# A graph layer on one core: the new x stored from a ring in the second aggregation, its deviation kept for the last stage, and half of the rounding constants made by GpSimd

### What does this kernel compute?

```python
xn = _layernorm(x, axis=-1)
x = x + _L0_gnn_ref(xn, edge_index, ...) + _L0_mix_ref(xn[None], ...)[0]
x = x + _L0_ffn_ref(_layernorm(x, axis=-1)[None], L0_ffn_weight)[0]

# the end of _L0_gnn_ref
h = gcn_conv(h, W2, b2, src, dst, N)
h = layer_norm(h, gamma2, beta2)
return jax.nn.gelu(h + residual, approximate=False)

# _L0_ffn_ref
x_amax = jnp.max(jnp.abs(x2d))
x_scale = FP8_MAX / jnp.maximum(x_amax, 1e-12)
x_fp8 = jnp.clip(x2d * x_scale, -FP8_MAX, FP8_MAX).astype(jnp.float8_e4m3fn)
...
res = jnp.matmul(x_fp8.astype(jnp.float32), w_fp8.astype(jnp.float32).T)
out = res * (1.0 / x_scale * (1.0 / w_scale))
```

### What does the change do?

In the second aggregation the new x of a tile goes to one of two small buffers (`newbuf`, which takes the place of the old `dev`), from which ScalarE's queue stores it; VectorE waits for the store of two tiles before. The deviation from the mean is written to the large buffer (`xdev`), and the last stage scales it with no bias. As before, ScalarE issues the loads of x and mix of a tile once the new x of two tiles before is made; they now stand behind its store. In the last stage GpSimd makes the rounding constants of the odd tiles, between its accumulating stores, VectorE those of the even tiles, and VectorE takes exponents two tiles ahead instead of one. The row mask is applied before the wait for the last spread. Some semaphores of early stages are merged, with the same events waited for.

```diff
@@ ScalarE, second aggregation
-                with act.Fori(0, T // 2) as i:
+                def x_and_mix(t, b):
+                    one = bass.ds(t, 1)
+                    act.dma_start(xbuf[:, b], x_t[one].rearrange("t p n -> (t p) n")).then_inc(conv2_xu[b], 16)
+                    act.dma_start(mixbuf[:, b], mix_dram[one].rearrange("t p n -> (t p) n")).then_inc(conv2_xu[b], 16)
+
+                def gelu2(t, b):
+                    act.wait_ge(conv2_pre, t + 1)
+                    act.activation(zbuf[:, b], zbuf[:, b], ACT.Gelu).then_inc(conv2_gelu, 1)
+
+                def keep(t, b):
+                    act.wait_ge(conv2_new, t + 3)
+                    act.dma_start(out_t[bass.ds(t, 1)].rearrange("t p n -> (t p) n"), newbuf[:, b]).then_inc(conv2_kept[b], 16)
+
+                for b in range(2):
+                    x_and_mix(b, b)
+                with act.Fori(0, LOOPS) as i:
                     for b in range(2):
                         t = i * 2 + b
-                        one = bass.ds(t, 1)
-                        act.wait_ge(conv2_new, t + 1)
-                        act.dma_start(xbuf[:, b], ...).then_inc(conv2_xu[b], 16)
-                        act.dma_start(mixbuf[:, b], ...).then_inc(conv2_xu[b], 16)
-                        act.wait_ge(conv2_pre, t + 1)
-                        act.activation(zbuf[:, b], zbuf[:, b], ACT.Gelu).then_inc(conv2_gelu, 1)
+                        gelu2(t, b)
+                        keep(t, b)
+                        x_and_mix(t + 2, b)
+                gelu2(T - 2, 0)
+                keep(T - 2, 0)
+                gelu2(T - 1, 1)
+                keep(T - 1, 1)
@@ SyncE
                 load_counts(sp, flag, conv2_c, conv2_low, conv2_agg)
-                for t in range(T):
-                    sp.wait_ge(conv2_new, t + 3)
-                    sp.dma_start(out_t[t], xnew[:, t]).then_inc(conv2_kept, 16)
@@ VectorE, second aggregation
-                    new = xnew[:, one, :].rearrange("p t n -> p (t n)")
+                    new = newbuf[:, b]
+                    dev = xdev[:, one, :].rearrange("p t n -> p (t n)")
                     dve.wait_ge(conv2_gelu, t + 1)
                     dve.wait_ge(conv2_sum, t + 1)
+                    dve.wait_ge(conv2_kept[b], i * 16 + 16)
                     dve.tensor_tensor(new, mixbuf[:, b], zbuf[:, b], ALU.add).then_inc(conv2_new, 1)
...
-                    dve.tensor_scalar(dev[:, b], new, nag[:, b, 0:1], None, ALU.subtract).then_inc(conv2_dev, 1)
+                    dve.tensor_scalar(dev, new, nag[:, b, 0:1], None, ALU.subtract).then_inc(conv2_dev, 1)
@@ GpSimd, last stage
-                pool.wait_ge(conv2_kept, 16 * T)
+                for b in range(2):
+                    pool.wait_ge(conv2_kept[b], 16 * (T // 2) + 16)
+                def rounding(t):
+                    pool.wait_ge(ffn_q, t + 1)
+                    pool.tensor_scalar(qpow[:, t % NQB], qpow[:, t % NQB], 2.0 ** -6, 1.5 * 2.0 ** 20, ALU.max, ALU.mult
+                                       ).then_inc(ffn_pow[t % 2], 1)
+
+                rounding(1)
+                rounding(3)
                 for t in range(T):
+                    if t % 2 == 1 and t + 4 < T:
+                        rounding(t + 4)
                     pool.wait_ge(ffn_o, t + 1)
                     pool.dma_start(out_t[t], obuf[:, t % NOB], accum_op=ALU.add).then_inc(ffn_out[t % NOB], 16)
@@ VectorE, last stage
+                link(dve.tensor_tensor(namax[:], namax[:], rowmask[:], ALU.mult))
                 dve.wait_ge(conv2_nrstd, T)
-                link(dve.tensor_tensor(nshown[:], nrstd[:], rowmask[:], ALU.mult))
-                link(dve.tensor_tensor(namax[:], namax[:], nshown[:], ALU.mult))
+                link(dve.tensor_tensor(namax[:], namax[:], nrstd[:], ALU.mult))
...
+                link(dve.tensor_scalar(qscale, nrstd[:], c(TMP2), FP8_MAX, ALU.mult, ALU.mult))
+
                 link(dve.tensor_scalar(c(X_SC), c(TMP2), FP8_MAX, None, ALU.mult))
-
-                link(dve.tensor_scalar(qscale, nrstd[:], c(X_SC), None, ALU.mult))
-                link(dve.scalar_tensor_tensor(out=qshift, in0=nmean[:], scalar=-1.0, in1=qscale,
-                                              op0=ALU.mult, op1=ALU.mult))
...
                 def rounding(t):
-                    dve.wait_ge(ffn_q, t * 2 + 1)
+                    dve.wait_ge(ffn_q, t + 1)
                     dve.tensor_scalar(qpow[:, t % NQB], qpow[:, t % NQB], 2.0 ** -6, 1.5 * 2.0 ** 20, ALU.max, ALU.mult
-                                      ).then_inc(ffn_q, 1)
+                                      ).then_inc(ffn_pow[t % 2], 1)
...
                 def add_big(t):
-                    dve.wait_ge(ffn_q, t * 2 + 2)
+                    dve.wait_ge(ffn_pow[t % 2], t // 2 + 1)
...
                 exponent(0)
                 rounding(0)
+                exponent(1)
                 for t in range(T):
                     add_big(t)
-                    if t + 1 < T:
-                        exponent(t + 1)
+                    if t + 2 < T:
+                        exponent(t + 2)
                     rounded(t)
-                    if t + 1 < T:
+                    if t % 2 == 1 and t + 1 < T:
                         rounding(t + 1)
@@ ScalarE, last stage
-                    act.activation(q32[:, t % NQB], xnew[:, t], ACT.Identity, bias=qshift[:, t:t + 1],
-                                   scale=qscale[:, t:t + 1]).then_inc(ffn_scaled, 1)
+                    act.activation(q32[:, t % NQB], xdev[:, t], ACT.Copy, scale=qscale[:, t:t + 1]).then_inc(ffn_scaled, 1)
...
-                act.wait_ge(ffn_setup, 9)
+                act.wait_ge(ffn_setup, 7)
                 for t in range(3):
                     scaled(t)
-                act.wait_ge(ffn_setup, 12)
+                act.wait_ge(ffn_setup, 11)
```

More of the change, by code:

```diff
@@ L181, in gps_layer_kernel @@
         y2 = regionA[:, :].bitcast(F16).rearrange("p (t h n) -> p t h n", t=T, h=2)
-        xnew = regionB[:, :].rearrange("p (t n) -> p t n", t=T)
+        xdev = regionB[:, :].rearrange("p (t n) -> p t n", t=T)
         def z32(at, n):
@@ L254, in gps_layer_kernel @@
         wsem = [sem(f"weight_loaded{i}") for i in range(7)]
-        rows_loaded = sem("rows_loaded")
-        mixrows_loaded = sem("mix_rows_loaded")
-        cols_loaded = sem("bias_columns_loaded")
+        rows_loaded = sem("rows_and_then_bias_of_mix_loaded")
+        mixrows_loaded = sem("mix_rows_and_then_last_weight_loaded")
+        cols_loaded = sem("bias_columns_and_then_w2_loaded")
         last_loaded = sem("last_destinations_loaded")
         prep_const = sem("prep_constants")
-        prep_zeroed = sem("prep_zeroed")
         prep_found = sem("prep_block_and_then_chunks_found")
@@ L311, in _ @@
             def _(pool):
[L312 to L315, removed]
+                pool.memset(ident[:], 0.0).then_inc(prep_const, 1)
+                pool.memset(ident16[:], 0.0).then_inc(prep_const, 1)
+                pool.memset(identb[:], 0.0).then_inc(prep_const, 1)
+                pool.memset(rowmask[:], 1.0).then_inc(prep_const, 1)
                 pool.iota(thr[:], pattern=[[WIN, QW]], base=0, channel_multiplier=WIN * QW,
@@ L318, in _ @@
                 pool.memset(half[:], -0.5).then_inc(prep_const, 1)
-                pool.wait_ge(prep_zeroed, 4)
+                pool.wait_ge(prep_const, 6)
                 for t in (ident, ident16, identb):
@@ L329, in _ @@
                 pool.memset(ones16[:], 1.0).then_inc(prep_const, 1)
-                pool.wait_ge(prep_const, 9)
+                pool.wait_ge(prep_const, 13)
                 pool.wait_ge(prep_found, 1)
@@ L347, in _ @@
             def _(pe):
-                pe.wait_ge(prep_const, 9)
+                pe.wait_ge(prep_const, 13)
                 for j in range(3 * K):
@@ L434, in _ @@
                 link(dve.tensor_copy(blocks_f, blocks_i))
-                dve.wait_ge(prep_const, 9)
+                dve.wait_ge(prep_const, 13)
                 link(dve.tensor_scalar(behind, blocks_f, thr[:, 0:1], None, ALU.is_lt, ALU.add,
@@ L751, in gps_layer_kernel @@
         att_acc = sem("att_columns_added")
-        att_zero = sem("att_zeroed")
         att_col = sem("att_column_sums")
@@ L902, in gps_layer_kernel @@
         w2raw, wfraw, wtmp, wpow = (late_weight(i) for i in range(4))
-        w2_loaded = sem("w2_loaded")
-        wf_loaded = sem("last_weight_loaded")
         hbuf = pair_of(4864)
@@ L927, in gps_layer_kernel @@
         xnbuf = pair_of(6912)
-        dev = pair_of(7936)
+        newbuf = pair_of(7936)
         onesq2 = z32(10880, P)
         bvoall = z32(11264, D)
-        conv2_bv = sem("conv2_bias_of_mix_loaded")
         ffn_ones = sem("ffn_block_of_ones_ready")
@@ L943, in gps_layer_kernel @@
         conv2_mix = sem("conv2_mix_steps")
-        conv2_kept = sem("conv2_new_x_stored")
+        conv2_kept = [sem(f"conv2_new_x_stored{b}") for b in range(2)]
         conv2_pre = sem("conv2_z_with_residual")
```

(46 more changed lines are left out.)

### What did one profiled run look like?

The page is one execution under the profiler, slowest core; times in us unless marked ns, Lnnn a source line. Parts: engine busy times, 40 slices in busy tenths (PEclk is TensorE's granted clock), DMA queues, the critical chain, the costliest instruction groups (busy, mean ns, idle before and its releaser), DMA issues. The chain is left out here.

```text
span 1937.9 us, 34496 instructions
## 1 busy us (share of the span) xinstructions
PE 1847.7 (95%) x11608; PEld 951.9 (49%) x11613; DVE 1337.3 (69%) x3646; ACT 819.8 (42%) x2166; POOL 584.1 (30%) x726
## 2 busy tenths in 40 slices
PE   7698999999999999999999999999999999999955
PEld 4355555555555555554544444444444444444422
DVE  5896899999999999997234333333334777777787
ACT  2334788888888888885111111111110000000047
POOL 3022555555555555651000000000001222222223
PEclk9699999999999999999899999999999999999989
DMA  7152111111111111112021111111112333333379
GB/s 250 54 174 98 43 43 42 43 42 42 42 43 43 42 43 42 42 42 83 1 85 61 61 61 61 61 61 61 61 61 89 125 111 118 124 124 114 117 201 123
DMA packets 57158, 151.83 MB, mean 78 GB/s; under 512 B 15826, under 2 KB 15954, under 8 KB 57027
## 3 DMA queue, kind: packets, MB, share of 16 engines
q1 hardware_dynamic: 39570, 117.75, 16.9%
q10 hardware_dynamic: 12384, 22.55, 3.6%
q0 software_dynamic: 5072, 9.87, 3.3%
HBM read 97.04 MB, written 53.10 MB: 77 GB/s over the span
## 5 line engine op out<-in xcount | busy, mean ns | idle before, releaser
L976 PE MATMUL ps<-regionA,regionZ 128*128 128x512 f16 (+1 forms) x2880 | 608.5, 361 | 3.9 <-DVE regionZ L1427 3.4
L1281 POOL TENSOR_SCALAR regionB<-col,regionB 128x128 f16<-128x128 f16 x480 | 362.0, 765 | 275.9 <-PE ps L987 261.2
L876 PE MATMUL ps<-regionA,regionZ 128*128 128x512 f16 x1740 | 383.4, 381 | 4.3 <-DMA regionZ<-counts_dram 4.3
L976 PEld LDWEIGHTS ps<-regionA,regionZ 128*128 128x128 f16 x2880 | 257.6, 98 | 252.8 <-DVE regionZ L1427 2.7
L876 PE MATMUL ps<-regionB,regionZ 128*128 128x512 f16 x1740 | 380.5, 379 | 0.0
L876 PEld LDWEIGHTS ps<-regionA,regionZ 128*128 128x128 f16 x1740 | 170.7, 98 | 211.4 <-issue 7.9
L876 PEld LDWEIGHTS ps<-regionB,regionZ 128*128 128x128 f16 x1740 | 170.2, 98 | 199.0
L1406 DVE TENSOR_SCALAR regionB<-col,regionB 128x128 f16<-128x128 f16 x960 | 224.1, 274 | 0.0
L1172 ACT CAST regionB<-ps 128x240 f16<-128x240 f32 x480 | 170.9, 357 | 104.0 <-PE ps L987 100.8
L1574 DVE SCALAR_TENSOR_TENSOR regionZ<-ps,f_z,rows 128x512 f32<-128x512 f32 x30 | 22.5, 751 | 277.0 <-PE ps L889 277.0
L1403 DVE TENSOR_TENSOR regionB<-col,regionB 128x240 f16<-128x240 f16 x480 | 201.7, 420 | 0.3 <-issue 0.3
(11 more groups left out here) (245 smaller groups left out, 1960.7 us busy)
## 6 DMA issues: line engine op xcount, KB each, us to landing
regionZ<-counts_dram SPq DMA_DIRECT2D x60, 960.0 KB, 4.7
counts_dram<-regionB SPq DMA_DIRECT2D x30, 928.0 KB, 3.7
regionZ<-in_x ACTq DMA_DIRECT2D x56, 256.0 KB, 2.7
mix_dram<-regionZ SPq DMA_DIRECT2D x30, 256.0 KB, 2.6
regionZ<-mix_dram ACTq DMA_DIRECT2D x30, 256.0 KB, 2.9
out<-regionB SPq DMA_DIRECT2D x30, 256.0 KB, 3.0
out<-regionZ POOLq DMA_DIRECT2D x30, 256.0 KB, 4.7
regionA<-in_W SPq DMA_DIRECT2D x3, 1024.0 KB, 14.2
```

Of the source, the lines that this page charges most:

```text
L876: pe.matmul(ps[:, b, :], cbuf[:, b, i, :], y[:, i, h, :], start=(i == 0 and h == 0), stop=False)
L976: ins = pe.matmul(ps[:, 2 + g % SB, 0:n], gparts[:, b, l, k, :], xparts[:, r, k, a:a + n], start=(k == 0 and l == 0 and r == 0), stop=(k = ...
L1281: ins = pool.tensor_scalar(lowhot[:, u % RING, q], col16[:, 0:P], column(low, t, u, q), None, ALU.is_equal)
```

### How fast was the old version?

| | |
|---|---|
| median of 3 runs | 1940.29 us (1938.3 to 1942.04) |
| the profiled execution | 1939.6 us, span 1937.9 us |
| busy share of the span | TensorE 95%, VectorE 69%, ScalarE 42%, GpSimd 30% |
| the second aggregation and the last stage | the last VectorE work of the aggregation ends at about 1860 us of the span; the last stage runs from there to the end |

### What happened to the run time?

New time over old: 1.012, so slower.

| | before | after |
|---|---|---|
| median | 1941.16 us | 1962.7 us (1961.96 to 1963.85) |
| ratio | | 1.012, 95% interval 1.0108 to 1.0132 |
| span of the profiled execution | 1937.9 us | 1960.2 us |

The change costs about 21.5 us. The windows of the kernel after, with the columns of the earlier trace rows, show where: the second aggregation is unchanged, TensorE without a gap, and in the last stage VectorE, ScalarE and the DMA engines are less busy than before. GpSimd, with its new operation, is busier, and so is TensorE, a little, at a lower granted clock.

What follows compares the result with a forecast made beforehand. The prediction took VectorE to pace the last stage at about 2.0 us a tile, with accumulating stores right behind at 1.9; 0.5 us from setup plus 1.4 from the period gave 1.9 us, so 1938.4 us, within 1933.5 to 1945.0.

Steps and rivals of the forecast that it cites:

- the period falls from 2.0 to about 1.95 at best: Last stage: time per tile, held by VectorE and then the accumulating stores, falls by 0.05 us over 28 tiles, 1.4 us.
- GpSimd 3.45 us for two tiles: Last stage: two issues of 0.904 us and one operation of at most about 1.65 us stay inside 3.9 us.
- The gain of 0.21 us a tile on VectorE: Last stage: half of the 0.424 us rounding constants go to GpSimd, some 6 us in 30 tiles.
- GpSimd's operation: Last stage: making a rounding constant on GpSimd takes at most about 1.65 us, like its addition of the same size.
- strongest way to the other side: Last stage: GpSimd's operation takes 3 us and paces two tiles at 4.8 us, giving 1952 us; slower had chance 0.14.
- The stores as the limit: Last stage: accumulating stores, DMA share 1.02, wait for one another at 1.9 us a tile, right behind VectorE.
- Storing the new x from the ring: Second aggregation: storing tile by tile instead of in one burst at the end counts for nothing; TensorE sets the pace.
- The shorter setup: Ahead of the last stage's first tile: row mask multiply, X_SC and qshift leave the chain, about 0.5 us.
- ScalarE's scaling, without its bias: Last stage: ScalarE, busy 9.61 of 10 us, loses the bias of its scaling; no separate gain in the sum.

### Why was the prediction wrong?

**The main cause.** The forecast was a gain of 1.9 us. The kernel became 21.5 us slower (1941.2 to 1962.7) because VectorE's instruction order in the last stage closed a loop of one tile across three engines. The new code puts the exponent of tile t+2 ahead of the rounding of tile t (the subtraction, `rounded` in the diff; `rounding` there makes the constant). The exponent needs that tile scaled; ScalarE scales tile t+2 only after the copy of tile t-1's transposes, since it runs three tiles ahead; and that copy needs the rounding of tile t-1. So the rounding of tile t waits for that of tile t-1 by way of TensorE and ScalarE: 0.70 us rounding, 0.41 transposes, about 0.5 until the scaling starts, 0.73 scaling, about 0.35 exponent, with the hand-overs 2.76 us. Before, the exponent taken in the same place was of tile t+1, scaled after the copy of tile t-2, so a pass of about that length was shared by two tiles and VectorE's own work, 2.00 us a tile, was the longer. From the first to the last rounding 30 tiles took 58.1 us before and 82.0 after. With nothing changed but ScalarE scaling four tiles ahead the kernel took 1946.1 us; with nothing changed but VectorE's exponent placed behind the rounding, 1945.3. With every constant made on VectorE again but the exponent still two tiles ahead it took 1963.8, and with the exponent back at one tile ahead 1939.3. The last two differ in the exponent's lookahead alone: two tiles ahead against a three-tile scaling is enough to make the loss, and GpSimd is not needed for it.

**The step that failed.** The forecast took the last stage's period as the longest of four busy sums: VectorE 2.0 us a tile less 0.21, ScalarE, the accumulating stores at 1.9, GpSimd 3.45 us for two tiles. From that came "the period falls from 2.0 to about 1.95 at best". The loop's wait was not among the terms, and it measured 2.83 us a tile. The moved line was read as a description of the change and never followed through the waits of the other engines. Sums bound a period from below only; after the change VectorE was busy 7.66 us of 10, ScalarE 6.26 and GpSimd 7.51, the DMA share was 0.61, and none of them filled the stage. The diff shows all that was needed: who waits for whom, and the distances two and three.

**The gain of 0.21 us a tile on VectorE.** Making half of the rounding constants on GpSimd was to save VectorE that much. It was not there either. Fifteen constants took 12.1 us, fourteen of them 0.83 us each beside GpSimd's operation; thirty without it took 12.7, 0.42 each. Moving half of them off saved VectorE 0.6 us in all. With the exponent placed behind the rounding the constants kept their 0.42 us, but then the addition beside GpSimd's operation took 0.98 us instead of 0.69: of 0.42 us saved in two tiles 0.29 were lost again.

**GpSimd's operation.** It was sized by its addition of the same size, 1.65 us, as an upper bound; it took 2.28 us in the kernel after, and with the loop cut 2.35 (scaling four tiles ahead) or 2.02 (exponent behind the rounding). The forecast's strongest way to the other side was this operation at 3 us, pacing the stage and giving 1952 us. That is not what made the kernel slow, but it is the next limit: with the scaling four tiles ahead GpSimd has no gap, 2.35 us and two issues of 1.02 each, 4.51 us with the hand-overs for two tiles, and the stage takes 2.23 us a tile instead of 2.00. That kernel is about 7 us slower (1946.1 against 1939.3) than the one with all constants on VectorE in the old order; the two also differ in their lookahead, so the 7 us are not the price of the move alone.

**The stores as the limit.** That the accumulating stores would hold the stage at 1.9 us a tile could not show in the kernel after. With constants on VectorE and the old order the DMA share was 1.04 between 1890 and 1900 us and the period 2.01, with VectorE busy 9.82 us of 10: both stood close to their limit, and what a faster VectorE alone would have won, 1.4 us by the forecast, no run shows.

**What held.** Storing the new x from the ring cost and gave nothing: the second aggregation took 364.2 us before and 364.4 after, from its first tile's last matmul to that of its last tile. The shorter setup gave about 0.4 us, where 0.5 was forecast for three small operations: the first scaling began 3.3 us after the first small operation before and 2.9 after. Two of the three left the chain. The multiplication by the row mask did not; it still stands there, ahead of the one by the spreads (chain of the kernel after: start us, us, what):

```profile
1857.77 0.20 DVE namax L1744
1857.99 0.20 DVE namax L1746
```

GpSimd had ended the last spread at 1857.05 us, so moving the mask ahead of the wait for it bought nothing. ScalarE's scaling, without its bias, fell from 0.83 to 0.72 us as forecast; with VectorE setting the pace again (constants on VectorE, exponent one tile ahead) no gain from it shows in the period, 2.01 us.

**The clock.** TensorE's granted clock fell from 1.00 to 0.62 between 1890 and 1900 us, a mixture of its levels of 1.2 and 2.4 GHz, and TensorE waited for roundings longer than before (34.2 us in the stage, 25.6 before). Its transposes are part of the loop: a pass is 2.76 us with them at 0.41 us and 2.97 at 0.62. The 27 passes of the loop take 2.90 us on the mean, 0.14 above the shorter one, so the clock accounts for about 4 of the 23.9 us that the 30 tiles lost. With the loop cut, by scaling four tiles ahead or by the exponent behind the rounding, the granted clock between 1890 and 1900 us was 1.00 again; the clock was not tried apart from the loop.

### What carries over to other kernels?

When a diff changes how far ahead one engine works, write down for each wait which tile it is of, and follow them round until they come back to the same instruction: the sum of durations on that circle divided by the number of tiles it advances is a lower bound of the period, beside the busy sums. In this kernel the number of tiles was the difference of two lookaheads, the scaling's less the exponent's: 3 - 1 = 2 before, 3 - 2 = 1 after, 4 - 2 = 2 with the scaling four tiles ahead. So a longer lookahead on one engine needs one as much longer on the engine that feeds it, or the instruction has to stand behind, not ahead of, the one that others wait for. A stage that gets slower while the engine that set its pace gets idler, and no other is full, is the sign of such a loop, and the chain of waits prints it.

### What did the runs show of the hardware?

When GpSimd begins its 128x512 operation, the next operation that VectorE begins takes longer than alone, with one input or with two. From the timeline of the kernel after (start us, us, engine, line, operation):

```profile
1896.43 2.28 POOL L1728 TENSOR_SCALAR regionZ<-regionZ 128x512 f32<-128x512 f32 x1 [1.17 <-DVE regionZ L1762]
1896.85 0.83 DVE L1767 TENSOR_SCALAR regionZ<-regionZ 128x512 f32<-128x512 f32 x1
...
1897.71 0.69 DVE L1772 TENSOR_TENSOR regionZ<-regionZ 128x512 f32<-128x512 f32 x1
```

The constant on VectorE takes 0.83 us here and 0.42 in the kernel without GpSimd's operation. It begins 0.42 us after GpSimd's and ends 1.03 us before it. The two-input addition behind it, still beside GpSimd's operation, keeps its 0.69 us. That is a matter of place and not of inputs, as the kernel with the exponent behind the rounding shows:

```profile
1893.42 0.42 DVE L1767 TENSOR_SCALAR regionZ<-regionZ 128x512 f32<-128x512 f32 x1
1893.60 2.02 POOL L1728 TENSOR_SCALAR regionZ<-regionZ 128x512 f32<-128x512 f32 x1 [0.49 <-DVE regionZ L1762]
...
1893.88 0.98 DVE L1772 TENSOR_TENSOR regionZ<-regionZ 128x512 f32<-128x512 f32 x1
```

Here the constant is under way when GpSimd begins and keeps its 0.42 us, and the addition is next and takes 0.98. Over the 45 operations of GpSimd in the three kernels that have them, the first VectorE operation begun behind GpSimd's start took 0.83 us instead of 0.42 (29 times, one input) or 0.98 instead of 0.69 (16 times, two inputs). Those under way at that start kept their time, and so did the later ones but for one of 0.67 us. Whether the longer operation stands still at first or runs slower, the records don't tell.

The Trainium skill, "SBUF — State Buffer", section "Who interferes with whom", says that a VectorE operation in a mode that takes two ports contends with GpSimd for a pair that they share, that whoever issues first has the pair for its whole instruction, and that the other "fully blocks". That the two disturb each other these traces confirm; that VectorE is held until GpSimd's instruction ends they do not: each of the 45 disturbed operations ended before GpSimd's did. Here the measurement decides; in which mode VectorE's operations ran, no row says.
